# Two buffers for the context operands of one attention, with loads asked for one batch ahead

## The chip, the cores and the metric

One core of one Trainium2 chip. The metric is the device time of one execution in microseconds (us), the median of the runs shown. The engines are TensorE (PE, with its weight loads as PEld), VectorE (DVE), ScalarE (ACT), GpSimd (POOL), SyncE (SP), which issues the loads, and sixteen DMA engines.

## The reference, cut to what matters

Four transformer-like blocks follow each other on x, of shape (32, 100, 128): 32 batches of 100 tokens, 128 channels. The change touches only the third, whose attention has one head over the 1444 context rows of its batch (`ctx_1024`, of shape (32, 1444, 128), here called `prototype_bank`), all in float32:

```python
nx = _layer_norm(x, ln_gamma, ln_beta)
q = nx @ Wq
k = prototype_bank @ Wk
v = prototype_bank @ Wv
scores = jnp.einsum('bth,bph->btp', q, k) * H ** (-0.5)
weights = jax.nn.softmax(scores, axis=-1)
evidence = jnp.einsum('btp,bph->bth', weights, v)
```

## The kernel before

The kernel is a chain of sixteen stages, each with barriers of all engines around it. The stage before the middle attention has folded Wk into the query, and the stage behind it applies Wv, so the middle attention (`attend2`, lines 1333 to 1483) works on the raw context. It needs each batch's context twice: as channels (`xt`, 128 partitions of 1444 columns, from `ctx_t`) for the scores, and as tokens (`xn`, 121 partitions of 12 chunks of 128, from `ctx_n`) for the values. There is one buffer of each.

The order of the work is written out by hand, one program for each engine, with semaphores between them (`at(n)` is the value after n counts; a count below zero is taken as zero). NB is 32.

- **SyncE** issues the loads: `load_channels` (one DMA of 722 KB, line 1363) and `load_tokens` (two DMAs on one semaphore: 11 chunks of 121 rows, 665.5 KB, line 1369, and a last chunk of 113 rows, 56.5 KB, line 1371). Channels of batch b wait until the scores of all batches before b are done (line 1361), tokens of b until the values of all batches before b are done (line 1368).
- **TensorE** runs `scores(b + 1)` and then `values(b)`. Scores wait for the channels, for the query copy `q` and for the exponentials of the batch before (which free the PSUM banks), and are three matmuls, that is six records, at line 1387. Values are twelve transposes of the normalised probabilities (line 1394) and, once the tokens are there (the wait at line 1397) and ScalarE has copied the transposes, twelve accumulating matmuls, 24 records, at line 1403.
- **ScalarE** takes the exponentials of b (line 1427), copies the query of b + 1 (line 1419), then copies the transposes of b out of PSUM (lines 1436 and 1438).
- **VectorE** normalises b (line 1468), takes the maximum of b + 1 (lines 1456 to 1458), and copies the result of b out (line 1472).

Of the kernel before, what the change touches and what calls it, by code (L numbers as in the profile page):

```python
# [12 lines left out]
P = 128  # L13
TOK = 100
CTX = 1444
# [5 lines left out]
KC = 121  # L21
CHUNKS = -(-CTX // KC)
KLAST = CTX - (CHUNKS - 1) * KC
# [56 lines left out]
def build(nc, x, ctx_t, ctx_n, cond_t, weights, cols, rows, const, out, NB, last=99, probe=None):  # L80
    NG = NB // GB
    with ExitStack() as top:
# [457 lines left out]
        def at(count):  # L540

            return OPEN + (max(count, 0) if isinstance(count, int) else count)
# [790 lines left out]
        def attend2():  # L1333
# [3 lines left out]
            with Stage("attend2") as st:  # L1337
                ps = st.ps
                q = st.sb("q", [P, TOK])
                xt = st.sb("ctx_channels", [P, CTX])  # L1340
                xn = st.sb("ctx_tokens", [KC, CHUNKS, P])
                prob = st.sb("prob", [TOK, CTX])
                probn = st.sb("prob_normal", [TOK, CTX])
                probT = st.sb("prob_turned", [KC, CHUNKS, TOK])
# [5 lines left out]
                xt_in, xn_in = st.sem("xt_in"), st.sem("xn_in")  # L1350
# [5 lines left out]
                with st.block() as block:  # L1356
                    @block.sync
                    def _(sp):
                        def load_channels(b):

                            sp.wait_ge(score_ps, at(b * 3))
                            sp.sem_inc(passed, 1)
                            sp.dma_start(xt[:, :], ctx_t[b]).then_inc(xt_in, 16)

                        def load_tokens(b):

                            sp.wait_ge(o_ps, at(b))
                            sp.sem_inc(passed, 1)
                            sp.dma_start(xn[:, 0:CHUNKS - 1, :],
                                         ctx_n[b, 0:(CHUNKS - 1) * KC, :].rearrange("(c p) d -> p c d", p=KC)).then_inc(xn_in, 16)  # L1370
                            sp.dma_start(xn[0:KLAST, CHUNKS - 1, :], ctx_n[b, (CHUNKS - 1) * KC:CTX, :]).then_inc(xn_in, 16)

                        load_channels(0)
                        for b in range(NB - 1):
                            load_channels(b + 1)
                            load_tokens(b)
                        load_tokens(NB - 1)

                    @block.tensor
                    def _(pe):  # L1380
                        def scores(b):
                            pe.wait_ge(xt_in, at((b + 1) * 16))
                            pe.wait_ge(q_ready, at(b + 1))

                            pe.wait_ge(prob_ready, at(b * 3))
                            for t, (k0, n) in enumerate(spans):
                                pe.matmul(ps[0:TOK, t, 0:n], q[:, :], xt[:, k0:k0 + n], start=True, stop=True).then_inc(score_ps, 1)

                        def values(b):
                            pe.wait_ge(turned_ready, at(b * 4))  # L1390
                            for t in range(3):
                                pe.wait_ge(norm_ready, at(b * 3 + t + 1))
                                for c in range(4 * t, 4 * t + 4):
                                    tr = pe.transpose(ps[0:rows_of[c], 3 + t, (c % 4) * TOK:(c % 4 + 1) * TOK],
                                                      probn[:, c * KC:c * KC + rows_of[c]], ident[0:TOK, 0:TOK])
                                tr.then_inc(turned_ps, 1)
                            pe.wait_ge(xn_in, at((b + 1) * 32))
                            pe.wait_ge(o_out, at(b))
                            for c in range(CHUNKS):
                                if c % 4 == 0:  # L1400

                                    pe.wait_ge(turned_ready, at((b * 4 + (c // 4 + 1 if c < 8 else 4))))
                                mm = pe.matmul(ps[:, 6, 0:TOK], xn[0:rows_of[c], c, :], probT[0:rows_of[c], c, :],  # L1403
                                               start=(c == 0), stop=(c == CHUNKS - 1))
                            mm.then_inc(o_ps, 1)


                        scores(0)
                        for b in range(NB - 1):
                            scores(b + 1)  # L1410
                            values(b)
                        values(NB - 1)

                    @block.scalar
                    def _(act):
                        def copy_q(b):
                            act.wait_ge(score_ps, at(b * 3))
                            act.sem_inc(passed, 1)
                            act.activation(q[:, :], QT[:, bass.ds(b * TOK, TOK)], ACT.Copy).then_inc(q_ready, 1)

                        def exponentials(b):

                            act.wait_ge(chain, at((b + 1) * 5))

                            act.wait_ge(norm_ready, at(b * 3))
                            for t, (k0, n) in enumerate(spans):
                                act.activation(prob[:, k0:k0 + n], ps[0:TOK, t, 0:n], ACT.Exp, scale=scale,
                                               bias=nm[:, 0:1], accum_out=den[:, t:t + 1]).then_inc(prob_ready, 1)

                        def turned(b):  # L1430

                            act.wait_ge(o_ps, at(b))
                            for t in range(3):
                                act.wait_ge(turned_ps, at(b * 3 + t + 1))
                                m = 4 if t < 2 else 3
                                act.activation(probT[:, 4 * t:4 * t + m, :],
                                               ps[0:KC, 3 + t, 0:m * TOK].rearrange("p (c q) -> p c q", c=m), ACT.Copy).then_inc(turned_ready, 1)
                            act.activation(probT[0:KLAST, CHUNKS - 1, :], ps[0:KLAST, 5, 3 * TOK:4 * TOK], ACT.Copy).then_inc(turned_ready, 1)

                        copy_q(0)  # L1440
                        for b in range(NB - 1):
                            exponentials(b)
                            copy_q(b + 1)
                            turned(b)
                        exponentials(NB - 1)
                        turned(NB - 1)

                    @block.vector
                    def _(dve):
                        def maximum(b):  # L1450

                            dve.wait_ge(prob_ready, at(b * 3))
                            link = Chain(dve, chain, b, 5)
                            for t, (k0, n) in enumerate(spans):
                                dve.wait_ge(score_ps, at(b * 3 + t + 1))
                                link(dve.tensor_reduce(mx[:, t:t + 1], ps[0:TOK, t, 0:n], AX.X, ALU.max))
                            link(dve.tensor_reduce(nm[:, 0:1], mx[:, :], AX.X, ALU.max, negate=True))
                            link(dve.tensor_scalar(nm[:, 0:1], nm[:, 0:1], scale, None, ALU.mult))

                        def normalise(b):  # L1460
                            dve.wait_ge(prob_ready, at(b * 3 + 3))
                            dlink = Chain(dve, norm_chain, b, 2)
                            dlink(dve.tensor_reduce(den1[:, 0:1], den[:, :], AX.X, ALU.add))
                            dlink(dve.reciprocal(rden[:, 0:1], den1[:, 0:1]))

                            dve.wait_ge(turned_ps, at(b * 3))
                            for t, (k0, n) in enumerate(spans):
                                dve.tensor_scalar(probn[:, k0:k0 + n], prob[:, k0:k0 + n], rden[:, 0:1], None, ALU.mult).then_inc(norm_ready, 1)

                        def copy_out(b):  # L1470
                            dve.wait_ge(o_ps, at(b + 1))
                            dve.tensor_copy(AT[:, 0, bass.ds(b * TOK, TOK)], ps[:, 6, 0:TOK]).then_inc(o_out, 1)  # L1472

                        maximum(0)
                        for b in range(NB - 1):
                            normalise(b)
                            maximum(b + 1)
                            copy_out(b)
                        normalise(NB - 1)
                        copy_out(NB - 1)  # L1480
# [355 lines left out]
```

## Time and profile before

| | |
|---|---|
| median of 3 runs | 5694.65 us (5692.41 to 5703.82) |
| profiled execution | 5695.68 us, of it span 5693.9 us |
| mean granted clock of TensorE over the span | 0.854 |
| middle attention, from the first load's issue to the last copy-out | 3560.2 to 4039.9 us of the span |
| TensorE busy in the whole span | 4541.6 us, 80% |
| DMA queue of SyncE, whole span | 395.97 MB, 31.2% of sixteen engines' time |

The profile is of one execution, and its times run from the start of the span. In rows of a timeline, an engine with a trailing q (SPq) is that engine's sequencer: for SyncE, the instruction that issues a DMA. A clock of 1.00 is TensorE's 2.4 GHz, 0.50 is 1.2 GHz. A DMA share of 1.00 means that all sixteen engines are moving packets, 0.06 is one of them.

### The profile page before, as it was taken

The page shows a single profiled execution, that of the slowest core. Times are in us where ns is not written, and L with a number is a line of the kernel's source. Part 1 is how long each engine was busy: PE and PEld are TensorE (multiplying, and loading weights), DVE is VectorE, ACT ScalarE, POOL GpSimd, SP SyncE. Part 2 cuts the span into 40 slices and gives each one's busy share as a digit, 9 for nine tenths or more (in the row PEclk, how much of TensorE's full clock was granted, in tenths as well). Part 3 has the DMA queues.
Part 4 walks back from the last instruction along what each step waited for, and adds up shares of the span by engine and source line. Part 5 has one row for each costly group of instructions (what it writes and reads, how often), then busy time and mean ns, then how long its engine had stood idle before and what let it go on. Part 6 is the DMA issues. An engine that isn't in the chain of part 4 may idle for free. (4 is left out here: it accounts for less than half of the span.)

```text
span 5693.9 us, 161443 instructions
## 1 busy us (share of the span) xinstructions
PE 4541.6 (80%) x65296; PEld 2675.4 (47%) x65296; DVE 3913.7 (69%) x7511; ACT 2966.0 (52%) x6431; POOL 1913.8 (34%) x2292
## 2 busy tenths in 40 slices
PE   4666999999974665999999976666687599999997
PEld 2333555555532433555555533455454355555553
DVE  2667888888743766888888854222223688888885
ACT  1223777777731222777777752222112277777775
POOL 2103333433202105555555500000000555555550
PEclk6557999999985566999999987777777699999999
DMA  1213444444300203444444410333100344444441
GB/s 31 43 22 77 102 112 97 104 112 96 67 7 18 42 15 83 96 96 96 96 96 96 90 24 1 104 104 98 43 0 1 83 96 96 95 95 94 96 95 32
DMA packets 417657, 406.29 MB, mean 71 GB/s; under 512 B 164532, under 2 KB 334388, under 8 KB 416664
## 3 DMA queue, kind: packets, MB, share of 16 engines
q1 hardware_dynamic: 416920, 395.97, 31.2%
q8 instruction: 523, 8.57, 0.7%
q14 instruction: 214, 1.75, 0.1%
HBM read 131.28 MB, written 2.25 MB: 23 GB/s over the span
## 5 line engine op out<-in xcount | busy, mean ns | idle before, releaser
L1264 DVE TRANSPOSE_TENSOR_REDUCE cross_block_max<-cross_psum 128x25 f32<-128x800 f32 x2304 | 2268.1, 1005 | 396.9 <-PE cross_psum L1072 356.9
L1204 ACT ACTIVATE cross_prob<-cross_psum 128x400 f32<-128x400 f32 x4608 | 2064.6, 501 | 457.0 <-PE cross_psum L1116 284.6
L1128 PE MATMUL cross_psum<-cross_prob,cross_v_and_ones 128*32 128x200 f32 x18432 | 1277.5, 348 | 77.5 <-DVEq L556 68.2
L1072 PE MATMUL cross_psum<-cross_q_packed,cross_k_packed 64*128 64x100 bf16 x18432 | 828.3, 209 | 131.2 <-DVE cross_block_max L1264 116.8
L1072 PEld LDWEIGHTS cross_psum<-cross_q_packed,cross_k_packed 64*128 64x128 bf16 x18432 | 479.6, 95 | 924.6 <-DVE cross_block_max L1264 479.7
L1116 PE MATMUL cross_psum<-cross_q_packed,cross_k_packed 64*128 64x100 bf16 x18432 | 820.1, 206 | 51.4 <-ACT cross_prob L1204 33.8
L1116 PEld LDWEIGHTS cross_psum<-cross_q_packed,cross_k_packed 64*128 64x128 bf16 x18432 | 545.3, 94 | 167.1 <-ACT cross_prob L1204 79.7
L1018 POOL CAST cross_k_part<-cross_k_rest 128x512 bf16<-128x512 f32 x288 | 176.2, 612 | 1256.0 <-ACT cross_k_rest L1177 1256.0
L1128 PEld LDWEIGHTS cross_psum<-cross_prob,cross_v_and_ones 128*32 128x32 f32 x18432 | 366.8, 108 | 279.7 <-DVEq L556 77.6
L1095 PE MATMUL cross_psum<-cross_ctx_channels,cross_w 128*128 128x512 f32 x576 | 342.5, 679 | 37.2 <-DMA cross_ctx_channels<-in_ctx_t 25.4
L1020 POOL TENSOR_TENSOR cross_k_rest<-cross_k_rest,cross_k_part 128x512 f32<-128x512 f32 x288 | 333.5, 1158 | 53.1 <-POOL cross_k_part L1021 35.5
L1023 POOL TENSOR_TENSOR cross_k_part<-cross_k_rest,cross_k_part 128x512 bf16<-128x512 f32 x288 | 333.4, 1158 | 52.1 <-POOL cross_k_part L1023 34.8
L748 ACT ACTIVATE self_prob<-self_psum 100x800 f32<-100x800 f32 x128 | 105.4, 836 | 459.2 <-PE self_psum L719 459.2
L1103 PE MATMUL cross_psum<-cross_w,cross_ctx_channels 128*128 128x128 f32 x2304 | 340.5, 293 | 0.0
L1103 PEld LDWEIGHTS cross_psum<-cross_w,cross_ctx_channels 128*128 128x128 f32 x2304 | 286.9, 196 | 89.2 <-issue 87.7
L1177 ACT ACTIVATE cross_k_rest<-cross_psum,bias_columns 128x512 f32<-128x512 f32 x288 | 197.9, 687 | 249.1 <-PE cross_psum L1095 249.1
L249 POOL MEMSET pre_ln_minus_half<- 100x4 f32 x4 | 0.4, 101 | 889.4 <-POOLq L130 889.4
L1403 PE MATMUL attend_psum<-attend_prob_turned,attend_ctx_tokens 121*128 121x100 f32 (+1 forms) x768 | 168.6, 416 | 149.9 <-DMA attend_ctx_tokens<-in_ctx_n 149.9
L1181 ACT ACTIVATE cross_v_and_ones<-cross_psum 128x512 f32<-128x512 f32 (+1 forms) x288 | 163.7, 568 | 227.7 <-PE cross_psum L1103 227.7
L699 PE MATMUL self_psum<-self_k_packed,self_q_packed 128*100 128x100 bf16 x1024 | 119.2, 294 | 147.3 <-DMA self_k_packed<-self_k_part 80.9
L1403 PEld LDWEIGHTS attend_psum<-attend_prob_turned,attend_ctx_tokens 121*128 121x128 f32 (+1 forms) x768 | 160.7, 321 | 155.4 <-DMA attend_ctx_tokens<-in_ctx_n 155.4
L1472 DVE COPY attn_channels<-attend_psum 128x100 f32<-128x100 f32 x32 | 8.4, 262 | 323.9 <-PE attend_psum L1403 323.9
(207 smaller groups left out, 5556.6 us busy)
## 6 DMA issues: line engine op xcount, KB each, us to landing
cross_k_packed<-cross_k_part SPq DMA_DIRECT2D x576, 384.0 KB
cross_ctx_tokens<-in_ctx_n SPq DMA_DIRECT2D x64, 704.0 KB, 4.6
attend_ctx_channels<-in_ctx_t SPq DMA_DIRECT2D x32, 722.0 KB, 7.5
cross_ctx_channels<-in_ctx_t SPq DMA_DIRECT2D x32, 704.0 KB, 5.3
attend_ctx_tokens<-in_ctx_n SPq DMA_DIRECT2D x32, 665.5 KB
cross_q_packed<-cross_q_part SPq DMA_DIRECT2D x576, 25.0 KB
self_q_packed<-self_q_part SPq DMA_DIRECT2D x192, 50.0 KB
self_k_packed<-self_k_part SPq DMA_DIRECT2D x192, 50.0 KB
```

The costliest lines, as they stand in the source:

```text
L1018: klink(pool.tensor_copy(kp[0][:, k], krest[:, k]))
L1020: klink(pool.tensor_tensor(krest[:, k], krest[:, k], kp[0][:, k], ALU.subtract))
L1023: klink(pool.tensor_tensor(kp[2][:, k], krest[:, k], kp[1][:, k], ALU.subtract))
L1072: mm = pe.matmul(flat[:, o:o + TOK], kx[rn][rows, pr, k0:k0 + P], qx[rn][rows, pr, :], start=True, stop=True, tile_position=(a * SLOT, 0))
L1095: pe.matmul(ps[:, bank_of("K", u, t, r), :], W[:, 0:P], xt[:, t * TBLK:(t + 1) * TBLK], start=True, stop=True).then_inc(k_ps, 1)
L1103: mm = pe.matmul(ps[:, bank, c * P:(c + 1) * P], xt[:, k0:k0 + P], W[:, P:2 * P], start=True, stop=True)
L1116: mm = pe.matmul(ps[:, bank_of("S", u, a, r), i // 2 * TOK:(i // 2 + 1) * TOK], kx[rs][rows, pr, k0:k0 + P], qx[rs][rows, pr, :], start=Tr ...
L1128: mm = pe.matmul(ps[32 * j:32 * j + 32, SUM, half_ * 2 * TOK:(half_ + 1) * 2 * TOK], v[rv][:, c0:c0 + 32], prob[:, k % PROBS, :, j * TOK:( ...
L1177: act.activation(krest[:, t * TBLK:(t + 1) * TBLK], ps[:, bank_of("K", u, t, r), :], ACT.Identity, bias=col(bk)).then_inc(k_ready, 1)
L1204: act.activation(prob[:, k % PROBS, a, :], ps[:, bank_of("S", u, a, r), 0:GT], ACT.Exp, scale=ISQ).then_inc(prob_ready, 1)
L1264: dve.tensor_reduce(bmax[:, u, :], flat[:, base:base + 2 * GT].rearrange("p (k i) -> p k i", i=32), AX.X, ALU.max, apply_transpose=True).t ...
L1403: mm = pe.matmul(ps[:, 6, 0:TOK], xn[0:rows_of[c], c, :], probT[0:rows_of[c], c, :], start=(c == 0), stop=(c == CHUNKS - 1))
```

## The change

Channels and tokens get two buffers each, and batch b uses buffer b % 2. The waits on the readers go back by one batch: channels of b wait for the scores of the batches before b - 1, tokens of b for the values of the batches before b - 1. Each load has a second wait: that the load of the same kind before it has landed. The loop on SyncE is written differently, but it issues the loads in the same order as before.

```diff
--- before.py
+++ after.py
@@ -1337,8 +1337,8 @@
             with Stage("attend2") as st:
                 ps = st.ps
                 q = st.sb("q", [P, TOK])
-                xt = st.sb("ctx_channels", [P, CTX])
-                xn = st.sb("ctx_tokens", [KC, CHUNKS, P])
+                xt = [st.sb(f"ctx_channels{s}", [P, CTX]) for s in range(2)]
+                xn = [st.sb(f"ctx_tokens{s}", [KC, CHUNKS, P]) for s in range(2)]
                 prob = st.sb("prob", [TOK, CTX])
                 probn = st.sb("prob_normal", [TOK, CTX])
                 probT = st.sb("prob_turned", [KC, CHUNKS, TOK])
@@ -1358,23 +1358,27 @@
                     def _(sp):
                         def load_channels(b):
 
-                            sp.wait_ge(score_ps, at(b * 3))
+                            sp.wait_ge(score_ps, at((b - 1) * 3))
+                            sp.wait_ge(xt_in, at(b * 16))
                             sp.sem_inc(passed, 1)
-                            sp.dma_start(xt[:, :], ctx_t[b]).then_inc(xt_in, 16)
+                            sp.dma_start(xt[b % 2][:, :], ctx_t[b]).then_inc(xt_in, 16)
 
                         def load_tokens(b):
 
-                            sp.wait_ge(o_ps, at(b))
+                            sp.wait_ge(o_ps, at(b - 1))
+                            sp.wait_ge(xn_in, at(b * 32))
                             sp.sem_inc(passed, 1)
-                            sp.dma_start(xn[:, 0:CHUNKS - 1, :],
+                            sp.dma_start(xn[b % 2][:, 0:CHUNKS - 1, :],
                                          ctx_n[b, 0:(CHUNKS - 1) * KC, :].rearrange("(c p) d -> p c d", p=KC)).then_inc(xn_in, 16)
-                            sp.dma_start(xn[0:KLAST, CHUNKS - 1, :], ctx_n[b, (CHUNKS - 1) * KC:CTX, :]).then_inc(xn_in, 16)
+                            sp.dma_start(xn[b % 2][0:KLAST, CHUNKS - 1, :], ctx_n[b, (CHUNKS - 1) * KC:CTX, :]).then_inc(xn_in, 16)
 
                         load_channels(0)
-                        for b in range(NB - 1):
-                            load_channels(b + 1)
+                        load_channels(1)
+                        load_tokens(0)
+                        for b in range(1, NB):
+                            if b + 1 < NB:
+                                load_channels(b + 1)
                             load_tokens(b)
-                        load_tokens(NB - 1)
 
                     @block.tensor
                     def _(pe):
@@ -1384,7 +1388,7 @@
 
                             pe.wait_ge(prob_ready, at(b * 3))
                             for t, (k0, n) in enumerate(spans):
-                                pe.matmul(ps[0:TOK, t, 0:n], q[:, :], xt[:, k0:k0 + n], start=True, stop=True).then_inc(score_ps, 1)
+                                pe.matmul(ps[0:TOK, t, 0:n], q[:, :], xt[b % 2][:, k0:k0 + n], start=True, stop=True).then_inc(score_ps, 1)
 
                         def values(b):
                             pe.wait_ge(turned_ready, at(b * 4))
@@ -1400,7 +1404,7 @@
                                 if c % 4 == 0:
 
                                     pe.wait_ge(turned_ready, at((b * 4 + (c // 4 + 1 if c < 8 else 4))))
-                                mm = pe.matmul(ps[:, 6, 0:TOK], xn[0:rows_of[c], c, :], probT[0:rows_of[c], c, :],
+                                mm = pe.matmul(ps[:, 6, 0:TOK], xn[b % 2][0:rows_of[c], c, :], probT[0:rows_of[c], c, :],
                                                start=(c == 0), stop=(c == CHUNKS - 1))
                             mm.then_inc(o_ps, 1)
```

The order of the DMAs on SyncE, at the start of the stage, before (a semaphore is shown by the name of its number's first user: `mid0_q_ps` stands for `score_ps`, `mid0_o_x_ready` for `o_ps`):

```order
L1363 DMA attend_ctx_channels<-in_ctx_t 128x1444 [waits mid0_q_ps] x2
L1369 DMA attend_ctx_tokens<-in_ctx_n 121x11x128 [waits mid0_o_x_ready]
L1371 DMA attend_ctx_tokens<-in_ctx_n 113x128
L1363 DMA attend_ctx_channels<-in_ctx_t 128x1444 [waits mid0_q_ps]
L1369 DMA attend_ctx_tokens<-in_ctx_n 121x11x128 [waits mid0_o_x_ready]
```

And with the change, where `self0_parts_ready` stands for `xt_in` and `self0_prepared` for `xn_in`:

```order
L1364 DMA attend_ctx_channels<-in_ctx_t 128x1444 [waits mid0_q_ps,self0_parts_ready] x2
L1371 DMA attend_ctx_tokens<-in_ctx_n 121x11x128 [waits mid0_o_x_ready,self0_prepared]
L1373 DMA attend_ctx_tokens<-in_ctx_n 113x128
L1364 DMA attend_ctx_channels<-in_ctx_t 128x1444 [waits mid0_q_ps,self0_parts_ready]
L1371 DMA attend_ctx_tokens<-in_ctx_n 121x11x128 [waits mid0_o_x_ready,self0_prepared]
```

No DMA has changed its place; the added waits are on the loads' own landing.

## Rows read from the trace of the kernel before

**Rows 1.** Windows view, middle attention; columns: busy us of each engine, granted clock, DMA share, GB/s
```profile
3562.00:4042.00 480.00, 319.90 (x1344) 247.00 (x1344) 125.56 (x352) 110.75 (x351) 0.00 (x0) 0.72 0.38 99
```

**Rows 2.** Waits view, same stretch; columns: total us, times, longest
```profile
PE attend_psum L1403 <- DMA attend_ctx_tokens<-in_ctx_n: 149.9, 32, 5.9
...
PE attend_psum L1387 <- DMA attend_ctx_channels<-in_ctx_t: 12.2, 2, 7.7
```

**Rows 3.** Waits view of SyncE's queue, same stretch
```profile
SPq L1368 <- PE attend_psum L1403: 283.8, 31, 13.8
```

**Rows 4.** Timeline, one batch; columns: start, us, engine, line, operation, idle before and releaser
```profile
3701.28 3.67 PE L1387 MATMUL attend_psum<-attend_ctx_channels,attend_q 128*100 128x484 f32 x6
3701.58 0.30 SPq L1369 DMA_DIRECT2D attend_ctx_tokens<-in_ctx_n  x1
...
3704.78 1.41 PE L1394 MATMUL attend_psum<-constants,attend_prob_normal 100*121 100x100 f32 x12
...
3705.04 2.25 SPq L1363 DMA_DIRECT2D attend_ctx_channels<-in_ctx_t  x1
...
3711.03 5.45 PE L1403 MATMUL attend_psum<-attend_prob_turned,attend_ctx_tokens 121*128 121x100 f32 x24 [4.84 <-DMA attend_ctx_tokens<-in_ctx_n]
...
3716.27 3.00 PE L1387 MATMUL attend_psum<-attend_ctx_channels,attend_q 128*100 128x484 f32 x6
```

**Rows 5.** Windows view, the same batch in half microseconds
```profile
3706.00:3706.50 0.50, 0.19 (x2) 0.02 (x1) 0.09 (x1) 0.50 (x2) 0.00 (x0) 1.00 0.84 147
...
3711.50:3712.00 0.50, 0.50 (x4) 0.50 (x4) 0.00 (x0) 0.00 (x0) 0.00 (x0) 0.50 0.06 23
```

**Rows 6.** Timeline, the last token load and the last batch
```profile
4025.16 0.29 SPq L1369 DMA_DIRECT2D attend_ctx_tokens<-in_ctx_n  x1
...
4026.34 2.72 PE L1394 MATMUL attend_psum<-constants,attend_prob_normal 100*121 100x100 f32 x12 [1.28 <-DVE attend_prob_normal L1468]
...
4034.19 5.44 PE L1403 MATMUL attend_psum<-attend_prob_turned,attend_ctx_tokens 121*128 121x100 f32 x24 [5.12 <-DMA attend_ctx_tokens<-in_ctx_n]
```

**Rows 7.** Tile view of the channels, their time from issue to landing
```profile
DMA to landing us min/median/max: 3.9/7.5/8.8
```

**Rows 8.** Windows view, the last token load, which runs alone
```profile
4029.50:4030.00 0.50, 0.00 (x0) 0.00 (x0) 0.00 (x0) 0.17 (x2) 0.00 (x0) 0.50 0.84 146
...
4032.00:4032.50 0.50, 0.00 (x0) 0.00 (x0) 0.00 (x0) 0.00 (x0) 0.00 (x0) 0.50 0.07 20
```

**Rows 9.** Windows view, first and last tenth with DMA traffic, in three batches
```profile
3702.50:3702.60 0.10, 0.10 (x1) 0.00 (x0) 0.10 (x2) 0.00 (x0) 0.00 (x0) 0.50 0.36 108
...
3712.20:3712.30 0.10, 0.10 (x3) 0.10 (x2) 0.00 (x0) 0.00 (x0) 0.00 (x0) 0.50 0.01 0
...
3717.50:3717.60 0.10, 0.10 (x2) 0.10 (x1) 0.10 (x2) 0.00 (x0) 0.00 (x0) 1.00 0.41 113
...
3726.80:3726.90 0.10, 0.10 (x2) 0.10 (x2) 0.00 (x0) 0.00 (x0) 0.00 (x0) 0.50 0.01 0
...
3893.50:3893.60 0.10, 0.10 (x1) 0.00 (x0) 0.10 (x2) 0.00 (x0) 0.00 (x0) 0.50 0.16 51
...
3903.50:3903.60 0.10, 0.10 (x2) 0.10 (x2) 0.00 (x0) 0.00 (x0) 0.00 (x0) 0.50 0.01 0
```

**Rows 10.** Timeline, start of the stage, batches 0 to 2
```profile
3564.09 4.05 PE L1387 MATMUL attend_psum<-attend_ctx_channels,attend_q 128*100 128x484 f32 x6 [7.72 <-DMA attend_ctx_channels<-in_ctx_t]
...
3568.69 0.31 SPq L1369 DMA_DIRECT2D attend_ctx_tokens<-in_ctx_n  x1
...
3572.58 4.92 PE L1387 MATMUL attend_psum<-attend_ctx_channels,attend_q 128*100 128x484 f32 x6 [4.44 <-DMA attend_ctx_channels<-in_ctx_t]
...
3579.58 2.92 PE L1403 MATMUL attend_psum<-attend_prob_turned,attend_ctx_tokens 121*128 121x100 f32 x24 [0.84 <-DMA attend_ctx_tokens<-in_ctx_n]
...
3582.34 2.59 PE L1387 MATMUL attend_psum<-attend_ctx_channels,attend_q 128*100 128x484 f32 x6
...
3588.69 0.29 ACT L1419 ACTIVATE attend_q<-q_channels 128x100 f32<-128x100 f32 x1
```

## The prediction

> **What bounds the kernel now.** I read the stage's windows first, then the waits, then one batch as a timeline, then DMA in half-microsecond windows. Only the middle attention, some 480 us of the span, can change. In it TensorE works 320 of 480 us at a mean granted clock of 0.72, no other compute engine comes near that, and the DMA engines are busy 38% of the time [rows 1]. The list of waits says what TensorE lacks in the rest: 149.9 us, in all 32 batches, it waits for the tokens at line 1403; for channels it waits only twice, 12.2 us, at the start [rows 2]. SyncE in turn waits 283.8 us for line 1403 before it may issue the tokens [rows 3]. That is a circle through one buffer: the values of a batch must end before the next tokens are asked for.
>
> One batch shows it [rows 4]. The tokens are issued at 3701.58, as the values of the batch before end. Scores of the next batch (3.67 us from 3701.28) and the transposes (1.41 us, to 3706.2) run meanwhile. The values start only at 3711.03: 9.45 us after the issue, 4.84 us after TensorE's last work. The batches come at (4034.19 - 3579.58) / 31 = 14.66 us [rows 6, 10].
>
> **What the loads cost by themselves.** This sets the new bound, so it needs more than the mean DMA share. In the batch above the share is 0.84 in the crowd at 3706, but at 3711.5, while the values already run, 0.06 at 23 GB/s: one engine of sixteen still at work [rows 5]. The last token load, with no channel load beside it, tells more: issued at 4025.16, its values start at 4034.19, 9.03 us later [rows 6]; in the crowd at 4029.5 0.84 of the engines move 146 GB/s, but at 4032.0 only 0.07, again one engine, moves 20 GB/s [rows 8]. So the remainder of 113 rows (line 1371, 56.5 KB, 2.9 us at that rate) goes through one engine, behind that engine's part of the large piece. A channel load alone takes 3.9 us from issue to landing, at the median 7.5 [rows 7]: it is issued 3.5 us behind the tokens and stands behind them. The tail at 3711.5 is then that same engine's sixteenth of the channels, 45 KB, 2.0 us at 23 GB/s.
>
> So per batch one engine works nearly without pause from the first token packet to the last channel packet. Three batches bracket this: 3702.5 to 3712.3, 3717.5 to 3726.9, 3893.5 to 3903.6, or 9.8, 9.4 and 10.1 us [rows 9]. The edges are tenths, so each may be 0.1 too long: 9.7 us in the mean. With perfect prefetch the loads cannot come faster than that, unless this engine's work shrinks.
>
> The Trainium skill ("DMA: Bandwidth & Descriptors", section on the anatomy of one DMA) fits a transfer as about 2.0 us fixed plus bytes over 436 GB/s, a fit made on the GpSimd path; for either load here that is an estimate of 3.7 us. The lone channel load agrees (3.9), the lone token load does not (9.03). By that rule both loads would fit well inside TensorE's work and the time would be that of the second rival below; the row decides here, and I go by 9.7.
>
> **The change, part by part.**
> 1. *Two buffers, the buffer waits one batch later.* Tokens of batch b now wait for the values of b-2, channels for the scores of b-2. The 149.9 us wait for the circle goes. The order of SyncE's DMAs is the same as before, so nothing is moved past anything, and no other queue is touched.
> 2. *New waits for the previous landing.* Tokens of b+1 are issued only when the tokens of b have landed; the same for channels. Behind SyncE's wait stand only the other loads of this stage. What it costs is a pause between landing and the first new packet. Nearest rows: tokens issued at 3701.58, first packet at 3702.5, so 0.9 us, plus the landing notice [rows 4, 9]. It is hidden if the busy engine has a channel load to do meanwhile: channels of b+2 are issued once those of b+1 have landed, some 2 us after the landing of tokens b-1, so they lie queued behind tokens b, and give the engine 2.0 us of work (the tail at 23 GB/s, [rows 5]) at exactly that moment. I take 0; the other bound, nothing hidden, is 10.9 us from issue to values when a channel load stands ahead: 3568.69 to 3579.58 [rows 10].
> 3. *Start.* Channels 1 and tokens 0 no longer wait for the scores of batch 0: they go out when channels 0 have landed, at about 3564.1 (the first scores start at 3564.09), the tokens about 0.4 us behind, at 3564.5 and not 3568.69 [rows 10]. Plus 10.9: tokens 0 are in at 3575.4.
> 4. *TensorE's own work per batch* must fit in 9.7. At the clock of the batch above: 5.45 + 3.00 + 1.41 = 9.86 us [rows 4]. At full clock: 2.92 + 2.59 + 1.41 = 6.9 us [rows 4, 10]. The circle of scores, exponentials and the next query copy takes 3582.34 to 3588.98, 6.6 us [rows 10]. The low clock in the values (0.50 at 3711.5, 1.00 at 3706.0, [rows 5]) comes after an idle stretch of about 5 us; those stretches go. So TensorE falls between 6.9 and 9.86, mostly below 9.7, and may be half a batch late without holding the loads, which have a buffer in hand.
> 5. *Extra semaphore waits and a second buffer in space*: no time; SyncE has 283.8 us of idle [rows 3] to hide 62 waits in. Without this cover a wait is one SyncE step ahead of an issue of 0.3 us [rows 4].
>
> **Sum.** Tokens 0 in at 3575.4; tokens 1 to 30 every 9.7: 3575.4 + 291 = 3866.4; tokens 31 have no channel load to follow, so landing to landing is the lone load, 9.03 + 0.1: 3875.5. Before, the last values start at 4034.2 [rows 6]; what follows is unchanged. Saved 158.7 us. The profiled execution took 5695.7 us (1 us above the median of 5694.65): **5537 us**.
>
> What is late next: the tokens still, at every batch, but by up to 2.8 us and not 4.84.
>
> **The rivals.**
> - *One load in flight, with the bubble (0.12).* If the channel load does not cover the pause of part 2, each batch costs 10.9 + 0.1 = 11.0 us: last values at 3575.4 + 330 + 9.1 = 3914.5, saved 119.7, **5576 us**. For it: both new waits stand in one in-order queue, and a channel issue itself lasts 2.25 us when the queue is full [rows 4]. Against: the channels have almost a whole batch to be issued in.
> - *TensorE becomes the bound at full clock (0.06).* If the loads spread better over the engines, only 6.9 us per batch remain: 3579.6 + 31 x 6.9 = 3793.5, saved 240.7, **5455 us**. For it: DMA share 0.38 [rows 1], which looks like room. Against: the single-engine tail is part of the same two DMAs, whose shapes stay.
> - *TensorE stays at 1.2 GHz throughout (0.04).* 5.44 + 4.92 + 2.72 = 13.1 us per batch [rows 6, 10]: 3579.6 + 406 = 3985.7, saved 48.5, **5647 us**. Against: the clock already rises in every batch with less work packed together.
> - *Slower: the crowd never ends (0.03).* With channels and tokens always in flight, the tail engine might always run at the crowded rate. There 146 GB/s over 0.84 x 16 engines are 10.9 GB/s each, against 20 to 23 alone [rows 8]. Its 60.5 KB of the large piece (if eleven engines share that), 56.5 of the remainder and 45 of channels, 162 x 1.024 = 166 KB, would take 15.2 to 15.5 us per batch. It decides from (4034.2 - 9.1 - 3575.4) / 30 = 15.0 us on; at 15.5 the last values start at 4049.5, **5711 us**, 0.3% slower. Against: the tail runs when the others are done, and they have less work.
> - *No effect (0.02).* If loads still went out at the old moments, because an older wait in SyncE's queue holds them, 5695 us. I see no such wait.
>
> **How the numbers follow.** The forecast has 0.73; its own range is 9.3 to 10.4 us per batch (the shortest bracket less 0.1; TensorE at 9.86 plus half a microsecond of gaps), so 5525 to 5558. The range reaches over the first rival, with 7 to 9 us beyond the outer values: 5518 to 5585; it leaves out the other rivals, 0.15. About 0.2%, or 11 us, is what a measurement of this kernel can tell from no change. Faster: 0.73 + 0.12 + 0.06 + 0.04 = 0.95; same 0.02; slower 0.03.
>
> **What would show it.** Right: the wait at line 1403 for tokens falls from 149.9 us to between 40 and 90, the values come every 9.4 to 10.2 us, the DMA share in the stage rises from 0.38 to about 0.56 (0.38 x 14.66 / 9.7 = 0.57), with hardly a window without any packet, the clock well above 0.72, and the stage ends about 159 us sooner. Wrong: batches near 11 us with empty DMA windows of about 1 us (the bubble), batches near 7 with no wait for tokens (the tail engine was not the limit), or a share of SyncE waits on landing with DMA engines idle.

## The result, and the profile after

The changed kernel takes 5500.8 us (median of 4 runs, 5498.01 to 5509.3); the kernel before took 5693.53 in the same comparison. The ratio is 0.9659, 95% interval 0.9647 to 0.9672. The prediction said 5537 us in 5518 to 5585: right in sign, but 36 us short of the gain, and the time lies below the range.

The profiled span is 5495.9 us. The middle attention, from the first load's issue to the last copy-out, went from 479.8 us (3560.15 to 4039.93) to 285.2 us (3555.01 to 3840.18), so the stage alone gave 194.6 us.

The windows view of the stage, which answers to [rows 1] (start:end, length, busy us of PE, PEld, DVE, ACT and POOL, granted clock, DMA share, GB/s):

```profile
3562.00:3845.00 283.00, 239.44 (x1341) 182.90 (x1339) 124.88 (x351) 111.65 (x351) 0.00 (x0) 0.88 0.58 165
```

The waits, as in [rows 2] and [rows 3], first of TensorE, then of SyncE's queue:

```profile
PE attend_psum L1407 <- DMA attend_ctx_tokens<-in_ctx_n: 33.2, 22, 2.6
```

```profile
SPq L1370 <- DMA attend_ctx_tokens<-in_ctx_n: 99.7, 31, 7.0
...
SPq L1363 <- DMA attend_ctx_channels<-in_ctx_t: 7.8, 17, 0.8
```

TensorE's wait for tokens is down from 149.9 to 33.2 us; it is now in 22 batches and not in 32. No wait of SyncE for the matmuls of the values (line 1403, now 1407) is left; it waits 99.7 us for the landing of the tokens before: the loads follow upon each other. The DMA share rose from 0.38 to 0.58 and the clock from 0.72 to 0.88.

One batch, which answers to [rows 4]:

```profile
3704.52 1.41 PE L1398 MATMUL attend_psum<-constants,attend_prob_normal 100*121 100x100 f32 x12
...
3706.32 2.92 PE L1407 MATMUL attend_psum<-attend_prob_turned,attend_ctx_tokens 121*128 121x100 f32 x24 [0.38 <-DMA attend_ctx_tokens<-in_ctx_n]
3706.34 0.30 SPq L1371 DMA_DIRECT2D attend_ctx_tokens<-in_ctx_n  x1
...
3708.16 3.43 SPq L1364 DMA_DIRECT2D attend_ctx_channels<-in_ctx_t  x1
...
3709.07 2.59 PE L1391 MATMUL attend_psum<-attend_ctx_channels,attend_q 128*100 128x484 f32 x6
...
3711.50 1.41 PE L1398 MATMUL attend_psum<-constants,attend_prob_normal 100*121 100x100 f32 x12
...
3714.64 4.23 PE L1407 MATMUL attend_psum<-attend_prob_turned,attend_ctx_tokens 121*128 121x100 f32 x24 [1.73 <-DMA attend_ctx_tokens<-in_ctx_n]
3714.66 0.30 SPq L1371 DMA_DIRECT2D attend_ctx_tokens<-in_ctx_n  x1
```

The values of one batch start at 3706.32 and of the next at 3714.64. Each time SyncE issues the next tokens 0.02 us later: both were waiting for the same landing. So the loads are the bound, as forecast, and TensorE waits 0.38 and 1.73 us where it waited 4.84. The values take 2.92 us at full clock in the first batch and 4.23 in the second, where the clock fell on the way (1.00 to 3716.00, then 0.52 in the next half microsecond).

DMA in half microseconds, as in [rows 5]:

```profile
3698.00:3698.50 0.50, 0.50 (x7) 0.50 (x6) 0.00 (x0) 0.20 (x2) 0.00 (x0) 1.00 0.06 23
...
3701.00:3701.50 0.50, 0.50 (x4) 0.50 (x4) 0.00 (x0) 0.00 (x0) 0.00 (x0) 0.50 0.85 158
...
3703.00:3703.50 0.50, 0.50 (x3) 0.25 (x2) 0.50 (x3) 0.00 (x0) 0.00 (x0) 1.00 0.09 25
...
3713.50:3714.00 0.50, 0.00 (x0) 0.00 (x0) 0.00 (x0) 0.50 (x2) 0.00 (x0) 1.00 1.14 449
```

The crowd is still there (0.85 at 158 GB/s), and so is the single engine (0.06 and 0.09). By the order of the queue it is, right after a token landing, at its channels, and at 3703 at its remainder of tokens. In the windows from 3697 to 3717 some engine is always at work. The share is no exact count of engines: it adds up the times of packets, which overlap, and reaches 1.14. One engine alone shows 0.06 to 0.07, so the 0.85 of the crowd fits eleven or twelve engines better than the fourteen that it seems to say. What differs from before is the pace, seen in the tile view's first and last issue of the large token piece:

```profile
L1371 SPq DMA_DIRECT2D attend_ctx_tokens<-in_ctx_n x32: 292/297/314, 3559.6 to 3826.3; - x32
```

(3826.3 - 3559.6) / 31 = 8.60 us per batch. The prediction had 9.7. The end of the stage, as in [rows 6]:

```profile
3826.31 0.29 SPq L1371 DMA_DIRECT2D attend_ctx_tokens<-in_ctx_n  x1
...
3834.44 5.44 PE L1407 MATMUL attend_psum<-attend_prob_turned,attend_ctx_tokens 121*128 121x100 f32 x24 [2.47 <-DMA attend_ctx_tokens<-in_ctx_n]
3839.92 0.26 DVE L1476 COPY attn_channels<-attend_psum 128x100 f32<-128x100 f32 x1 [8.82 <-PE attend_psum L1407]
```

The last token load, alone in its queue as before, takes 8.13 us from issue to values (3826.31 to 3834.44). Before it took 9.03 [rows 6]. The same two DMAs, again alone, are 0.9 us faster: something about the load itself has changed, not only its company.

### The profile page after: what moved, and what is told of

The parts are those of the page before. It is cut to its first block and busy times, and to the rows that moved or that the text cites. A ratio compares the mean times of both kernels' runs of the same rounds, so it can differ in the third digit from the quotient of the medians.

```text
span 5495.9 us, 161443 instructions
## 1 busy us (share of the span) xinstructions
PE 4457.0 (81%) x65296; PEld 2610.9 (48%) x65296; DVE 3913.1 (71%) x7511; ACT 2969.0 (54%) x6431; POOL 1914.2 (35%) x2292
## 5 line engine op out<-in xcount | busy, mean ns | idle before, releaser
L1095 PE MATMUL cross_psum<-cross_ctx_channels,cross_w 128*128 128x512 f32 x576 | 339.5, 674 | 38.7 <-DMA cross_ctx_channels<-in_ctx_t 26.7
L1002 POOL TENSOR_TENSOR cross_ctx_tokens<-cross_ctx_tokens,cross_mean_rstd 128x512 f32<-128x512 f32 x192 | 211.8, 1103 | 15.1
L1086 PE MATMUL cross_psum<-constants,cross_ctx_tokens 128*128 128x128 f32 x768 | 133.6, 300 | 97.4 <-POOL cross_ctx_tokens L1002 92.0
L998 POOL TENSOR_TENSOR cross_ctx_tokens<-cross_ctx_tokens,cross_rstd 128x512 f32<-128x512 f32 x192 | 206.2, 1074 | 12.0 <-POOL cross_mean_rstd L993 12.0
```

The lines of the kernel that those rows point to most:

```text
L998: pool.tensor_tensor(xn[:, c, :], xn[:, c, :], rstd[:, c].rearrange("p (c o) -> p c o", o=1).to_broadcast([P, 4, P]), ALU.mult).then_inc(s ...
L1002: pool.tensor_tensor(xn[:, c, :], xn[:, c, :], mrstd[:, c].rearrange("p (c o) -> p c o", o=1).to_broadcast([P, 4, P]), ALU.subtract).then_ ...
L1095: pe.matmul(ps[:, bank_of("K", u, t, r), :], W[:, 0:P], xt[:, t * TBLK:(t + 1) * TBLK], start=True, stop=True).then_inc(k_ps, 1)
```

## The experiments

The loads' pace, the quantity in question, is given below as the interval between issues of the large token piece, mean over 31, from the tile view of each run. For the kernel before it is (4025.2 - 3568.7) / 31 = 14.73 us:

```profile
L1369 SPq DMA_DIRECT2D attend_ctx_tokens<-in_ctx_n x32: 292/297/313, 3568.7 to 4025.2; - x32
```

In the expectations, "token stretch" is the time from the first to the last token packet of a batch. Where a mean over packets is given below, it is taken over all 46208 packets of 512 bytes (32 x 1444 token rows) in the trace of that run.

### Is one engine's remainder the bound?

The 113 remaining rows were loaded as 112 and 1, in the changed kernel:

```diff
-sp.dma_start(xn[b % 2][0:KLAST, CHUNKS - 1, :], ctx_n[b, (CHUNKS - 1) * KC:CTX, :]).then_inc(xn_in, 16)
+sp.dma_start(xn[b % 2][0:112, CHUNKS - 1, :], ctx_n[b, (CHUNKS - 1) * KC:CTX - 1, :]).then_inc(xn_in, 16)
+sp.dma_start(xn[b % 2][112:KLAST, CHUNKS - 1, :], ctx_n[b, CTX - 1:CTX, :]).then_inc(xn_in, 16)
```

(and 48 in place of 32 in the two waits on `xn_in`).

> The changed kernel, with the last 113 token rows loaded as 112 and 1. Theory (the loads are still the bound, through the one engine that takes the 113 rows behind its part of the large piece): that engine loses some 105 packets, about 2.9 us of its 8.4 us per batch, TensorE becomes the bound at 6.7 to 6.9 us per batch, the time falls by 31 x 1.55 = 48 us to about 5452 us (5443 to 5470). Rival (the pause between a landing and the next issue sets the batch, not an engine's work): the batch stays near 8.4 us, 5495 to 5510 us, or longer by the extra issue.

Measured: 5449.2 us, ratio 0.9575 (0.9561 to 0.9589). The pace and TensorE's wait for tokens:

```profile
L1371 SPq DMA_DIRECT2D attend_ctx_tokens<-in_ctx_n x32: 311/314/327, 3559.5 to 3779.1; - x32
```

```profile
PE attend_psum L1408 <- DMA attend_ctx_tokens<-in_ctx_n: 6.1, 11, 1.0
```

(3779.1 - 3559.5) / 31 = 7.08 us per batch, and TensorE's wait is 6.1 us in all. The expectation reckoned with 8.4 us per batch before the edit, where the tile view gives 8.60; less 1.55 this is 7.05. The theory holds: the engine with the remainder was the bound. Without it TensorE nearly is; SyncE still waits 124.7 us for landings:

```profile
SPq L1370 <- DMA attend_ctx_tokens<-in_ctx_n: 124.7, 28, 5.5
```

The Trainium skill ("DMA: Bandwidth & Descriptors", section on why a DMA increments its semaphore by 16) explains the odd shapes: a DMA from SyncE is spread over the largest number of engines, at most 16, that divides its slowest dimension, always the lowest-numbered ones. By that rule 121 rows go to 11 engines, 113 to one, 112 and 128 to sixteen, and the engine with the 113 rows is always among the eleven. The traces agree: the remainder of 113 runs at a share of 0.06 to 0.09, and with 112 rows in its place the pace falls from 8.60 to 7.08 us.

The same edit in the kernel before, with one buffer:

> The kernel before, with only the last 113 token rows loaded as 112 and 1, one buffer as before. Theory (one engine's remainder is the tail of every token load): the token load shrinks from about 9.0 to 6.2 us, a batch from 14.66 to about 12.0, the time falls by 32 x 2.7 = 86 us to about 5607 us (5595 to 5625). Rival (the load is slow for another reason, as the total of small packets): under 0.3% from the kernel before, 5680 to 5700 us.

Measured: 5622.5 us, ratio 0.988 (0.9863 to 0.9896).

```profile
L1369 SPq DMA_DIRECT2D attend_ctx_tokens<-in_ctx_n x32: 310/315/322, 3567.0 to 3944.4; - x32
```

(3944.4 - 3567.0) / 31 = 12.17 us, 2.56 less than 14.73. In place of the 86 us expected it gave 68, with the same sign and mechanism: a load whose end is not one engine's comes sooner even where nothing is loaded ahead.

### Why are the loads faster than 9.7 us per batch?

The first theory was that the busy engine, which has channels ahead of its tokens now, starts later than the others and so escapes their crowd. Two runs bear on it. One keeps channels out of the queue ahead of the tokens:

```diff
 sp.wait_ge(o_ps, at(b - 1))
+sp.wait_ge(xt_in, at(min(b + 2, NB) * 16))
```

> The changed kernel, but tokens of a batch are issued only when the channels of the next batch have landed, so that no channel load stands ahead of them in any engine's queue. Theory (the token part shrank from 7.7 to some 6.6 us because the engine with the remainder now starts behind its channels, later than the others, and is out of their crowd): without channels ahead the stretch is 7.7 us again and the pause of about 1.2 us shows, 11.0 us per batch, 5581 us (5565 to 5595). Rival (the token part is shorter for another reason, such as the second buffer's place): token stretch 6.6, batch 10.0 us, 5550 us (5540 to 5560).

Measured: 5539.4 us, ratio 0.9731 (0.9716 to 0.9745).

```profile
L1372 SPq DMA_DIRECT2D attend_ctx_tokens<-in_ctx_n x32: 292/302/318, 3561.8 to 3869.1; - x32
```

(3869.1 - 3561.8) / 31 = 9.91 us. Not 11.0, but 1.31 more than the 8.60 of the changed kernel, which is about the pause between a landing and the next packets (0.9 us and the landing notice, [rows 4, 9]). The token stretch is 6.87 us in the mean of 32 batches, against 7.77 in the kernel before. So the gain does not need channels ahead of the tokens; the rival had it right, with a time 0.6 us below its range. The other run makes the engine late in the kernel before, by issuing the remainder first:

```diff
+sp.dma_start(xn[0:KLAST, CHUNKS - 1, :], ctx_n[b, (CHUNKS - 1) * KC:CTX, :]).then_inc(xn_in, 16)
 sp.dma_start(xn[:, 0:CHUNKS - 1, :],
              ctx_n[b, 0:(CHUNKS - 1) * KC, :].rearrange("(c p) d -> p c d", p=KC)).then_inc(xn_in, 16)
-sp.dma_start(xn[0:KLAST, CHUNKS - 1, :], ctx_n[b, (CHUNKS - 1) * KC:CTX, :]).then_inc(xn_in, 16)
```

> The kernel before, with the 113 remaining token rows issued ahead of the large piece, nothing else changed. Theory (an engine that starts its part of the large piece later than the others spends less of it in the crowd): the engine with the remainder does 113 rows in 3 us first and then its 121 packets mostly alone, token stretch 7.7 to about 6.7 us, batch 14.66 to 13.7, 5663 us (5652 to 5673). Rival (the shorter token part in the changed kernel comes from the preparation of the packets being hidden behind the channels): no change, 5685 to 5700 us.

Measured: 5713.44 us, ratio 1.0043 (1.0029 to 1.0057): slower, where the theory had it faster.

```profile
L1370 SPq DMA_DIRECT2D attend_ctx_tokens<-in_ctx_n x32: 482/657/1686, 3571.6 to 4049.1; - x32
```

(4049.1 - 3571.6) / 31 = 15.40 us (line 1370 is the large piece here). The theory fell with both runs. The 0.67 us per batch that this order costs lie in the load itself: the token stretch grew from 7.77 to 8.36 us in the mean, where the theory had 6.7. Why it grew was not found out.

What was left was the tiles' place. In the list of addresses of the built program the one token buffer of before starts at byte 93280 of each partition, 96 past a multiple of 256. The second channel buffer pushes the two token buffers of the changed kernel to 99072 and 105216, both multiples of 256. An unused tile of 160 bytes moves the old buffer to such a place, 93440:

```diff
 xt = st.sb("ctx_channels", [P, CTX])
+st.sb("pad", [P, 40])
 xn = st.sb("ctx_tokens", [KC, CHUNKS, P])
```

> The kernel before, with an unused tile of 160 bytes between channels and tokens, which moves the one token buffer from 96 bytes past a multiple of 256 bytes of SBUF (address 93280) to a multiple of 256 (93440), where both token buffers of the changed kernel happen to lie. Theory (the token part shrank from 7.7 to 6.9 us because of where the buffer starts): token stretch 6.9 us, batch 14.66 to 13.8, time down by 27 us to 5664 us (5654 to 5674). Rival (the shorter part needs the second buffer, or loads that overlap): no change, 5682 to 5698 us.

Measured: 5660.87 us, ratio 0.993 (0.9906 to 0.9953).

```profile
L1370 SPq DMA_DIRECT2D attend_ctx_tokens<-in_ctx_n x32: 292/297/313, 3569.6 to 3990.8; - x32
```

```profile
3990.76 0.29 SPq L1370 DMA_DIRECT2D attend_ctx_tokens<-in_ctx_n  x1
...
3999.03 5.44 PE L1404 MATMUL attend_psum<-attend_prob_turned,attend_ctx_tokens 121*128 121x100 f32 x24 [4.37 <-DMA attend_ctx_tokens<-in_ctx_n]
```

(3990.8 - 3569.6) / 31 = 13.59 us, 1.14 less, with no instruction changed but for the addresses. The pad moves the tiles behind the tokens too, but it is the loads that became shorter: the last one, which runs alone, takes 8.27 us (3990.76 to 3999.03) where it took 9.03. A token packet takes 33.6 ns in the mean and not 38.7. The other way round, a tile of 24 columns (96 bytes) ahead of the token buffers of the changed kernel:

> The changed kernel, with an unused tile of 96 bytes ahead of the token buffers, so that both start 96 bytes past a multiple of 256, as the one buffer before did. Theory (place of the buffer): the loads take 9.3 to 9.7 us per batch again, 5528 to 5540 us, as the prediction had it. Rival (the place does not matter): 5495 to 5508 us.

Measured: 5536.25 us, ratio 0.9711 (0.9693 to 0.973). The pace and the wait for tokens:

```profile
L1372 SPq DMA_DIRECT2D attend_ctx_tokens<-in_ctx_n x32: 293/296/318, 3564.5 to 3863.0; - x32
```

```profile
PE attend_psum L1408 <- DMA attend_ctx_tokens<-in_ctx_n: 51.1, 20, 3.2
```

```profile
3862.97 0.29 SPq L1372 DMA_DIRECT2D attend_ctx_tokens<-in_ctx_n  x1
...
3872.15 5.44 PE L1408 MATMUL attend_psum<-attend_prob_turned,attend_ctx_tokens 121*128 121x100 f32 x24 [3.24 <-DMA attend_ctx_tokens<-in_ctx_n]
```

(3863.0 - 3564.5) / 31 = 9.63 us, close to the 9.7 of the prediction. The last load, alone, takes 9.18 us again, and a packet 38.4 ns in the mean, against 32.9 in the changed kernel. So the place of the buffer is the cause of the faster loads. That the time meets the forecast to a microsecond is chance: the kernel before took 5700.37 us beside this run, and the ratio would make it 5530 of the 5694.65 us on which the prediction rests. With 32 columns (128 bytes) instead:

> The changed kernel, with an unused tile of 128 bytes ahead of the token buffers: they start 128 bytes past a multiple of 256, but on a multiple of 64. Two readings of the theory: if a multiple of 256 is what counts, each 512-byte row is cut in three pieces as with 96 bytes, and the time is that of the run with 96 bytes, 5528 to 5540 us; if a multiple of 64 is enough, the time is that of the changed kernel, 5495 to 5508 us. Rival (the place does not matter): 5495 to 5508 us, with the run with 96 bytes there as well.

Measured: 5524.47 us, ratio 0.969 (0.967 to 0.971).

```profile
L1372 SPq DMA_DIRECT2D attend_ctx_tokens<-in_ctx_n x32: 292/302/318, 3560.0 to 3847.7; - x32
```

(3847.7 - 3560.0) / 31 = 9.28 us, between the two, as are its packets with 35.8 ns in the mean: slower than at a multiple of 256, not as slow as at 96 past it. So neither reading holds as written. The Trainium skill ("DMA: Bandwidth & Descriptors", section on how a descriptor splits into AXI transactions) says that a descriptor is cut at multiples of 256 bytes, so that by its count a row of 512 bytes is two transactions at such a multiple and three elsewhere. It tells this of bytes that are fetched; here it is the written side that has moved, so to carry it over is an assumption. The runs agree that elsewhere is slower (9.28 and 9.63 against 8.60 us). By that count 128 and 96 past it would cost the same three, and here they differ; why stays open.

### The parts of the change alone

Channels in two buffers, tokens as before (one buffer, at a multiple of 256 here):

```diff
-sp.wait_ge(o_ps, at(b - 1))
+sp.wait_ge(o_ps, at(b))
-sp.dma_start(xn[b % 2][:, 0:CHUNKS - 1, :],
+sp.dma_start(xn[:, 0:CHUNKS - 1, :],
...
```

> Only the channels get two buffers and earlier loads; tokens have one buffer and the waits of before. The token buffer lies on a multiple of 256 here. Theory (the channels were never waited for after the start, so their half of the change is worth nothing, and the place of the token buffer is worth 27 us): 5664 us (5650 to 5676). Rival (the place is worth nothing, the channels' half neither): 5682 to 5698 us. Rival (early channels stand in the tokens' way on the engine with the remainder): over 5700 us.

Measured: 5657.06 us, ratio 0.9922 (0.9903 to 0.9941), the same as the run with the pad alone (0.993). TensorE still waits for tokens in all but one batch:

```profile
PE attend_psum L1407 <- DMA attend_ctx_tokens<-in_ctx_n: 124.8, 31, 4.7
```

So the channels' half by itself gives nothing but the place that it gives the tokens. Tokens in two buffers, at multiples of 256, channels as before:

```diff
-xt = [st.sb(f"ctx_channels{s}", [P, CTX]) for s in range(2)]
+xt = st.sb("ctx_channels", [P, CTX])
+st.sb("pad", [P, 40])
...
-sp.wait_ge(score_ps, at((b - 1) * 3))
+sp.wait_ge(score_ps, at(b * 3))
```

> Only the tokens get two buffers and earlier loads, both on a multiple of 256; channels have one buffer and wait for the scores of the batch before, as in the kernel before. Theory (the circle of the tokens was the whole wait; channels asked for after the scores still come before the tokens land): within 0.3% of the changed kernel, 5495 to 5518 us. Rival (the channels become the wait, as they stand behind the tokens in the queue and may now be asked for only after them): 5540 us and more.

Measured: 5518.43 us, ratio 0.9681 (0.9667 to 0.9696), just above the upper edge. Its waits and pace:

```profile
PE attend_psum L1408 <- DMA attend_ctx_tokens<-in_ctx_n: 35.3, 21, 2.6
...
PE attend_psum L1392 <- DMA attend_ctx_channels<-in_ctx_t: 18.9, 13, 8.4
```

```profile
L1372 SPq DMA_DIRECT2D attend_ctx_tokens<-in_ctx_n x32: 292/296/318, 3565.3 to 3845.8; - x32
```

(3845.8 - 3565.3) / 31 = 9.05 us. TensorE waits for channels in 13 records and not once at the start alone: once the tokens come early, channels asked for late are late now and then. Almost the whole gain is the tokens' half, with the place of its buffers in it; the channels' half is worth some 0.4 us per batch on top of it.

Last, the landing wait, which the prediction put at nothing. Each token buffer gets a semaphore of its own, so SyncE need not wait for the tokens before:

```diff
-xt_in, xn_in = st.sem("xt_in"), st.sem("xn_in")
+xt_in, xn_in = st.sem("xt_in"), [st.sem(f"xn_in{s}") for s in range(2)]
...
-sp.wait_ge(xn_in, at(b * 32))
...
-pe.wait_ge(xn_in, at((b + 1) * 32))
+pe.wait_ge(xn_in[b % 2], at((b // 2 + 1) * 32))
```

> The changed kernel, with a semaphore for each token buffer in place of one for both, so that SyncE need not wait for the landing of the tokens before. Theory (the landing wait costs nothing, since the engine with the remainder has a channel load to do meanwhile): 5493 to 5508 us, as the changed kernel. Rival (the wait leaves a pause on that engine): up to 1 us per batch back, 5470 to 5485 us.

Measured: 5482.55 us, ratio 0.9615 (0.9598 to 0.9632), below the changed kernel's interval.

```profile
L1370 SPq DMA_DIRECT2D attend_ctx_tokens<-in_ctx_n x32: 293/309/959, 3569.2 to 3818.8; - x32
L1372 SPq DMA_DIRECT2D attend_ctx_tokens<-in_ctx_n x32: 2266/4264/5112, 3569.5 to 3819.1; - x32
```

(3818.8 - 3569.2) / 31 = 8.05 us, 0.55 less than 8.60. The rival was right: the landing wait does cost, some 17 us in all by the pace (31 x 0.55) and 25 by the two ratios. SyncE now spends 4.26 us in the median on issuing the remainder (4264 ns), where the changed kernel spends 1.15; its waiting seems to have moved from the semaphore into the issue.

### A version that beats both

The large piece as 112 rows and 9, the remainder as 112 and 1, in the changed kernel:

```diff
-sp.dma_start(xn[b % 2][:, 0:CHUNKS - 1, :],
-             ctx_n[b, 0:(CHUNKS - 1) * KC, :].rearrange("(c p) d -> p c d", p=KC)).then_inc(xn_in, 16)
+sp.dma_start(xn[b % 2][0:112, 0:CHUNKS - 1, :],
+             ctx_n[b, 0:(CHUNKS - 1) * KC, :].rearrange("(c p) d -> p c d", p=KC)[0:112]).then_inc(xn_in, 16)
+sp.dma_start(xn[b % 2][112:KC, 0:CHUNKS - 1, :],
+             ctx_n[b, 0:(CHUNKS - 1) * KC, :].rearrange("(c p) d -> p c d", p=KC)[112:KC]).then_inc(xn_in, 16)
...
```

> The changed kernel, with the large piece loaded as 112 rows and 9 rows, and the remainder as 112 and 1. Theory (with the remainder spread, TensorE is the bound at 6.7 to 6.9 us per batch, and a further spread has little left to give): 5436 to 5452 us, level with the run that spreads the remainder alone (5449) or up to 0.2% below. Rival (four DMAs per batch and a denser crowd of 512-byte packets cost more than they give): 5458 us or more.

Measured: 5446.9 us, ratio 0.9552 (0.9536 to 0.9569), level with the spread remainder alone (0.9575). The pace, and SyncE's waits before tokens:

```profile
L1371 SPq DMA_DIRECT2D attend_ctx_tokens<-in_ctx_n x32: 325/326/350, 3566.3 to 3777.2; - x32
```

```profile
SPq L1370 <- PE attend_psum L1410: 109.9, 30, 5.0
...
SPq L1370 <- DMA attend_ctx_tokens<-in_ctx_n: 2.5, 1, 2.5
```

(3777.2 - 3566.3) / 31 = 6.80 us. SyncE waits for TensorE again (109.9 us, line 1410), and only once for a landing: the bound has gone over from the loads to TensorE, close to the 6.9 us per batch that the second rival had worked out for it.

## Why the prediction missed

- **The circle through one buffer** was the wait, and it went. Tokens were what TensorE waited for, and channels alone give nothing. Right.
- **The new bound is one engine's work.** Right: spreading the 113 rows takes it away.
- **Its size, 9.7 us per batch, is the step that failed.** It measured 8.60. The 9.7 was read from loads into a buffer 96 bytes past a multiple of 256 bytes; the change moves the token buffers to multiples of 256 without saying so, and there the loads are faster. With the buffers put back to the old remainder the pace is 9.63. The prediction listed "a second buffer in space" under "no time"; that sentence is the fault. Of the 36 us missed, 34.4 lie in the thirty steps from the landing of tokens 0 to that of tokens 30 (3569.70 to 3826.31, or 256.6 us where the sum had 291). Another 1.0 lies in the last load (8.13 for 9.13), and the rest at the start.

```profile
3569.70 0.31 SPq L1371 DMA_DIRECT2D attend_ctx_tokens<-in_ctx_n  x1
```

- **The landing wait at 0** was wrong too, on the other side: it costs 0.55 us per batch. It is part of the 9.63 of that run as well. If it costs as much there, which no run shows, the loads themselves would take about 9.1 us at the old place (an estimate: 9.63 less 0.55). So the bracket of 9.7, taken from bursts with no such wait, came near 9.63 partly by luck.
- **The start.** Tokens 0 went out 4.56 us after the first load's issue (3559.57 - 3555.01); forecast was 4.35 (3564.5 - 3560.15). They were in after 14.69 us (3569.70, when the next are issued); forecast was 15.25. Right, within 0.6 us.
- **TensorE** fell between 6.9 and 9.86: 239.44 us of work in the stage are 7.5 per batch. It was late at the start and made it up. Right; the clock rose to 0.88.
- **The signs to look for.** A wait of 40 to 90 us, in every batch and up to 2.8: it was 33.2, in 22 batches, up to 2.6. A share of 0.56: 0.58. The clock: right. The pace of 9.4 to 10.2 and the end of the stage 159 us sooner: missed, with 8.60 and 194.6.
- **The rivals.** The bubble of 11.0 us did not show; made on purpose, without channels ahead, it gives 9.91, and its 1.31 us above 8.60 are what the rival had (11.0 less 9.7). TensorE as the bound came about only once the remainder was spread. TensorE at 1.2 GHz, the endless crowd and no effect did not occur.

## What to carry to other kernels

When a wait on a load goes, the next bound is that load's slowest engine, not the mean DMA share: look for stretches in which one sixteenth of the engines works, and cut the rows in multiples of sixteen. And before a load's duration is carried over to a changed kernel, ask whether the change moves its tile in SBUF: an added buffer shifts every tile allocated behind it, and a shift of a few dozen bytes was worth as much here as a small change of the schedule. Try the shift alone, with an unused tile.

## What was not expected of the hardware

- Loads of 512-byte rows depend on where their tile starts in the partition: 8.60, 9.28 and 9.63 us per batch at 0, 128 and 96 bytes past a multiple of 256, in the same program otherwise. Their packets take 32.9, 35.8 and 38.4 ns in the mean. Most of it arises in the crowd: the packets of the last tail, where one engine works alone, take 27.0, 27.0 and 28.2 ns.
- Issuing a small single-engine piece ahead of the large one, and not behind it, cost 0.67 us per batch (15.40 against 14.73). The cause is open.
